# A GNN layer with a routed FFN: wider slot rows, 122-row writes, two row buffers and an unrolled stream

### What is the reference?

```python
x = x + relu(adj @ (item_feat @ W_item.T + b_item) + layernorm(x) @ W_user.T + b_user)   # x1, 10000 x 128, adj 10000 x 10000
h = layernorm(x)                                     # 10000 x 128
probs = softmax(h @ gate_w + gate_b)                 # 8 experts
idx, prb = argmax(probs), max(probs)
pos = (cumsum(one_hot(idx)) * one_hot(idx)).sum(-1) - 1
kept = pos < 1563                                    # capacity of an expert
y = relu(h @ w1[idx] + b1[idx]) @ w2[idx] + b2[idx]  # 128 -> 512 -> 128
x = x + nan_to_num(y * prb * kept)
```

### What was edited?

A slot row now holds x1, probability, token and the normalised row (258 values, 1032 bytes, in place of 132). The experts load each row once, into one of four buffers, transpose the normalised part directly, and add the result into the row in place; the normalisation on ScalarE, the second load and the separate result buffers go. Blocks have 122 rows and an expert 13 of them, in groups of 4, 3, 3 and 3. The rows to scatter have two buffers. x1 is stored for every block, without a branch, and earlier. VectorE takes the gate's sums one chunk later and the counts three chunks later. The adjacency has 8 buffers in place of 10, and the loops over blocks and scatters are unrolled.

```diff
-RAW = 10
+RAW = 8
-ROWS = 112
-BLOCKS = 14
+ROWS = 122
+BLOCKS = 13
-GROUPS = [4, 4, 3, 3]
+GROUPS = [4, 3, 3, 3]
-W = 132
-MEAN, RSTD, PROB, TOKEN = 128, 129, 130, 131
+PROB, TOKEN, XN, W = 128, 129, 130, 258
+NATS = 4
         def blocks(e, body):
-            body(0, 0)
-            body(1, 1)
-            with e.Fori(1, NB // 2) as i:
-                body(i * 2, 0)
-                body(i * 2 + 1, 1)
+            for u in range(NB):
+                body(u, u % 2)
-                    if c == 6 and not (type(u) is int and u < 2):
-                        store_x1(u - 2)
+                    if c == 20 and u >= 1:
+                        store_x1(u - 1)
             def store_x1(v):
-                wait_alone(sp, most_ready, v + 1)
-                sp.wait_ge(consts_in, 32)
-                most = sp.value_load(most_i[0:1, 0:1])
-                with sp.If(most > C):
-                    sp.dma_start(out_v[v], pay[:, :, 0:D]).then_inc(x1_stored, 16)
-                with sp.Else():
-                    sp.sem_inc(x1_stored, 16)
+                sp.wait_ge(x1_ready, v + 1)
+                sp.dma_start(out_v[v], pay[v % 2][:, :, 0:D]).then_inc(x1_stored[v % 2], 16)
             def add_x1(v, par):
-                if not (type(v) is int and v == 0):
-                    dve.wait_ge(scattered, v * (16 * TJ))
-                    dve.wait_ge(x1_stored, v * 16)
+                if v >= 2:
+                    dve.wait_ge(scattered[par], v // 2 * (16 * TJ))
+                    dve.wait_ge(x1_stored[par], v // 2 * 16)
             def norm_2(v):
-                nc.vector.tensor_copy(pay[:, :, MEAN], mv2[:, :, 0])
-                    last = nc.vector.tensor_scalar(xn2[:, j, :], pay[:, j, 0:D], ...
+                    last = nc.vector.tensor_scalar(pay[v % 2][:, j, XN:W], pay[v % 2][:, j, 0:D], ...
-                        if c == 24:
+                        if c == 25:
                             gate_shift(u - 1)
-                        if c == 32:
+                        if c == 35:
                             place(u - 1)
-                        if c == 33:
+                        if c == 36:
                             address(u - 1)
-                        if c == 34:
+                        if c == 37:
                             slots_of(u - 1)
-            with pool.Fori(0, NB) as v:
+            for v in range(NB):
                 scatter(v)
...
-            def load_x(e, q):
-                if at(e, 2):
-                    sp.wait_ge(xs_ready, e * G - G)
+            def load_x(e):
                 for g in range(G):
-                    load_rows(e, g, natx[q], natx_first if e == 0 and g == 0 else natx_full[q])
+                    if at(e, NATS):
+                        sp.wait_ge(written[e % NATS], (e // NATS) * (16 * BLOCKS))
...
+                    sp.dma_start(nat[e % NATS][:, GFIRST[g]:GFIRST[g] + GROUPS[g], :], rows_at(page, GROUPS[g])) ...
-            def load_r(e, q):
...
-            def normalise(e, q, g):
...
             def result(e, q, g):
-                if at(e, 1):
-                    dve.wait_ge(written[g], e * (16 * GROUPS[g]))
-                    row = natr[q][:, GFIRST[g] + k, :]
-                    last = nc.vector.scalar_tensor_tensor(out=res[g][:, k, :], in0=ps_o[b][:, k, :], ...
+                    row = nat[e % NATS][:, GFIRST[g] + k, :]
+                    last = nc.vector.scalar_tensor_tensor(out=row[:, 0:D], in0=ps_o[b][:, k, :], ...
             def turn_x(e, q, g):
-                pe.wait_ge(xs_ready, e * G + (g + 1))
+                    pe.wait_ge(nat_full[e % NATS], landed(e))
-                    last = nc.tensor.transpose(ps_x[:, k * ROWS:(k + 1) * ROWS], xs[q][:, GFIRST[g] + k, :],
+                    last = nc.tensor.transpose(ps_x[:, k * ROWS:(k + 1) * ROWS], nat[e % NATS][:, GFIRST[g] + k, XN:W],
```

More of the change, by code:

```diff
@@ L30 @@
 AHEAD = 2
-ROWS = 112
-BLOCKS = 14
+ROWS = 122
+BLOCKS = 13
 CP = ROWS * BLOCKS
-GROUPS = [4, 4, 3, 3]
-GFIRST = [0, 4, 8, 11]
+GROUPS = [4, 3, 3, 3]
+GFIRST = [0, 4, 7, 10]
 G = len(GROUPS)
@@ L47 @@
 EMPTY = E * REGION
-IDENT, TRI, ONES, REV, EOFF, TOK0, PBASE, PSTART, CONST_W = 0, 128, 256, 384, 416, 448, 452, 564, 676
+IDENT, TRI, ONES, REV, EOFF, TOK0, PBASE, PSTART, CONST_W = 0, 128, 256, 384, 416, 448, 452, 556, 660
 WIT, WUT, BITEM, ITREST, GATEW, GATEB, BUSER, B1, B2, WEIGHT_W = 0, 128, 256, 384, 400, 408, 440, 441, 473, 481
@@ L92, in stream @@
         a_lo = [sb(f"a_lo{i}", [P, CT * U], f32r) for i in range(SPLIT)]
-        early = sb("early", [P, 4 * CT * P])
+        early = sb("early", [P, max(4 * CT * P, max(GROUPS) * W)])
         itm = [early[:, i * CT * P:(i + 1) * CT * P] for i in range(4)]
@@ L110, in stream @@
         rstd1 = sb("rstd1", [TP, TJ])
+        rstd2 = sb("rstd2", [TP, TJ])
         xn1 = sb("xn1", [TP, TJ, D])
-        xn2 = sb("xn2", [TP, TJ, D])
         xn1t = sb("xn1t", [P, U])
@@ L131, in stream @@
         slot = sb("slot", [TP, TJ])
-        slot_i = sb("slot_i", [TP, TJ], i32)
+        slot_i = [sb(f"slot_i{i}", [TP, TJ], i32) for i in range(2)]
         tok = sb("tok", [TP, TJ])
-        most = sb("most", [TP, 1])
-        most_i = sb("most_i", [TP, 1], i32)
         tail_i = sb("tail_i", [1, E], i32)
@@ L155, in stream @@
         xn1_ready, xn1_turned, xn1t_ready = sem("xn1_ready"), sem("xn1_turned"), sem("xn1t_ready")
-        relu_ready, relu_turned, x1_ready, x1_stored = sem("relu_ready"), sem("relu_turned"), sem("x1_ready"), sem("x1_stored")
+        relu_ready, relu_turned, x1_ready = sem("relu_ready"), sem("relu_turned"), sem("x1_ready")
         st2_ready, mv2_ready, std2_ready, rstd2_ready = sem("st2_ready"), sem("mv2_ready"), sem("std2_ready"), sem("rstd2_ready")
@@ L160, in stream @@
         shifted_ready, exp_ready, rowsum_ready, counts_made = sem("shifted_ready"), sem("exp_ready"), sem("rowsum_ready"), sem("counts_made")
-        slots_ready, scattered = sem("slots_ready"), sem("scattered")
-        most_ready = sem("most_ready")
+        slots_ready, scattered = sem("slots_ready"), [sem(f"scattered{i}") for i in range(2)]
         placed, summed, set_up = sem("placed"), sem("summed"), sem("set_up")
@@ L243, in _ @@
             sp.dma_start(w2r_0[:], w2[0].rearrange("(f p) d -> p f d", p=P)).then_inc(w_first, 16)
-            store_x1(NB - 2)
+            store_x1(NB - 1)
             fill_tails()
-            store_x1(NB - 1)
             sp.wait_ge(empty_set, 16)
-            sp.wait_ge(x1_stored, 16 * NB)
             sp.wait_ge(w_first, 32)
@@ L408, in stats_2 @@
                 for j in range(TJ):
-                    last = nc.vector.bn_stats(st2[:, j, :], pay[:, j, 0:D])
+                    last = nc.vector.bn_stats(st2[:, j, :], pay[v % 2][:, j, 0:D])
                 last.then_inc(st2_ready, 1)
@@ L417, in norm_2 @@
                 dve.wait_ge(std2_ready, v + 1)
-                nc.vector.tensor_copy(pay[:, :, MEAN], mv2[:, :, 0])
-                nc.vector.reciprocal(pay[:, :, RSTD], std2[:]).then_inc(rstd2_ready, 1)
+                nc.vector.reciprocal(rstd2[:], std2[:]).then_inc(rstd2_ready, 1)
                 dve.wait_ge(rstd2_ready, v + 1)
@@ L423, in norm_2 @@
                 for j in range(TJ):
-                    last = nc.vector.tensor_scalar(xn2[:, j, :], pay[:, j, 0:D], mv2[:, j, 0:1], pay[:, j, RSTD:RSTD + 1],
+                    last = nc.vector.tensor_scalar(pay[v % 2][:, j, XN:W], pay[v % 2][:, j, 0:D], mv2[:, j, 0:1], rstd2[:, j:j + 1],
                                                    ALU.subtract, ALU.mult)
@@ L452, in softmax @@
                 step(v, nc.vector.tensor_tensor(prob[:], ex[:], wide(rsum[:]), ALU.mult))
-                step(v, nc.vector.reduce_max(pay[:, :, PROB], prob[:], AX))
+                step(v, nc.vector.reduce_max(pay[v % 2][:, :, PROB], prob[:], AX))
             def choose(v):
-                step(v, nc.vector.tensor_tensor(cand[:], prob[:], wide(pay[:, :, PROB]), ALU.is_equal))
+                step(v, nc.vector.tensor_tensor(cand[:], prob[:], wide(pay[v % 2][:, :, PROB]), ALU.is_equal))
                 step(v, nc.vector.tensor_tensor(cand[:], cand[:], cst[0:TP, REV:REV + TJ * E].rearrange("p (j e) -> p j e", e=E), ALU.mult))
@@ L484, in slots_of @@
             def slots_of(v):
-                nc.vector.tensor_copy(pay_i[:, :, TOKEN], tok[:])
+                nc.vector.tensor_copy(pay[v % 2][:].bitcast(i32)[:, :, TOKEN], tok[:])
                 nc.vector.tensor_scalar(tok[:], tok[:], float(U), None, ALU.add)
@@ L488, in slots_of @@
                 dve.wait_ge(placed, v + 1)
-                nc.vector.reduce_max(most[:], carry[:], AX)
                 nc.vector.reduce_sum(slot[:], where[:], AX).then_inc(summed, 1)
                 dve.wait_ge(summed, v + 1)
-                nc.vector.tensor_copy(slot_i[:], slot[:]).then_inc(slots_ready, 1)
-                nc.vector.tensor_copy(most_i[:], most[:]).then_inc(most_ready, 1)
+                nc.vector.tensor_copy(slot_i[v % 2][:], slot[:]).then_inc(slots_ready, 1)
```

(88 more changed lines are left out.)

16 lines of the change are left out of this document (1 added, 15 removed).

### What does the profiler show before the change?

How to read it: one execution, slowest core, us unless ns; L and a number is a source line. 1 busy time by engine, 2 the same in 40 slices (tenths; PEclk the granted TensorE clock), 3 DMA queues, 4 the chain that set the end, 5 groups by cost and what they waited for, 6 DMA issues and landing times. The chain is left out here.

```text
span 1461.0 us, 24192 instructions
## 1 busy us (share of the span) xinstructions
PE 1366.4 (94%) x6452; PEld 1127.6 (77%) x6452; DVE 1241.6 (85%) x2196; ACT 1057.0 (72%) x1353; POOL 273.9 (19%) x198
## 2 busy tenths in 40 slices
PE   7999999999999999999999999999999991899872
PEld 5778888888888888887888888888788881799862
DVE  6779999999999999998999999998999982698761
ACT  4667778778777777787777877877778761898850
POOL 0000210101101101101011011010110111188875
PEclk9999999999999999999999999999999995899995
DMA  8999999899999899899899989989989963555540
GB/s 291 288 332 385 353 324 400 336 338 388 332 371 362 325 390 342 329 394 325 328 375 332 403 332 348 385 326 370 350 330 397 338 253 79 145 163 144 157 115 12
DMA packets 177863, 448.82 MB, mean 307 GB/s; under 512 B 22943, under 2 KB 72165, under 8 KB 177780
## 3 DMA queue, kind: packets, MB, share of 16 engines
q1 hardware_dynamic: 167796, 439.95, 83.0%
q0 software_dynamic: 9984, 8.04, 1.9%
HBM read 428.26 MB, written 23.33 MB: 309 GB/s over the span
## 5 line engine op out<-in xcount | busy, mean ns | idle before, releaser
L266 ACT ACTIVATE a_hi<-raw 128x1000 fp32r<-128x1000 f32 x780 | 794.9, 1039 | 201.2 <-PE acc L586 170.2
L373 DVE TENSOR_TENSOR a_lo<-raw,a_hi 128x1000 fp32r<-128x1000 f32 x780 | 892.6, 1193 | 35.7 <-ACT a_hi L266 26.5
L584 PE MATMUL acc<-a_hi,h_hi 128*128 128x500 f32 x1580 | 638.2, 404 | 8.2 <-DVE a_lo L373 7.9
L586 PE MATMUL acc<-a_hi,h_lo 128*128 128x500 f32 x1580 | 614.6, 389 | 0.0
L585 PE MATMUL acc<-a_lo,h_hi 128*128 128x500 f32 x1580 | 613.4, 388 | 0.0
L584 PEld LDWEIGHTS acc<-a_hi,h_hi 128*128 128x128 f32 x1580 | 297.3, 188 | 82.8 <-DVE a_lo L373 24.5
L586 PEld LDWEIGHTS acc<-a_hi,h_lo 128*128 128x128 f32 x1580 | 296.9, 188 | 62.2
L585 PEld LDWEIGHTS acc<-a_lo,h_hi 128*128 128x128 f32 x1580 | 297.7, 188 | 57.8 <-issue 4.4
L659 POOL DMA_INDIRECT slots<-pay,slot_i x80 | 128.5, 1606 | 1005.0 <-DVE slot_i L492 875.4
L1050 POOL DMA_INDIRECT out<-res,natr x112 | 144.6, 1291 | 72.5 <-DVE res L938 46.3
L838 ACT ACTIVATE hr<-ps,wgt 128x336 f32<-128x336 f32 (+1 forms) x128 | 67.4, 606 | 6.9 <-PE ps L1002 6.4
(11 more groups left out here) (116 smaller groups left out, 908.7 us busy)
## 6 DMA issues: line engine op xcount, KB each, us to landing
raw<-adj_main SPq DMA_DIRECT2D x780, 500.0 KB, 6.6
xin<-x_in SPq DMA_DIRECT2D x20, 250.0 KB
early<-item_t SPq DMA_DIRECT2D x39, 128.0 KB, 3.1
natx<-slots SPq DMA_DIRECT2D x16, 231.0 KB, 2.9
natr<-slots SPq DMA_DIRECT2D x16, 231.0 KB, 3.1
y_all<-yt SPq DMA_DIRECT2D x16, 224.0 KB, 3.4
out<-pay SPq DMA_DIRECT2D x12, 250.0 KB
natx<-slots SPq DMA_DIRECT2D x16, 173.2 KB
```

Source lines behind the costliest of these rows:

```text
L266: nc.scalar.activation(a_hi[c % SPLIT][:, 0:tiles(c) * U], source(c), ACT.Copy).then_inc(hi_ready, 1)
L373: nc.vector.tensor_tensor(a_lo[c % SPLIT][:, 0:n], source(c), a_hi[c % SPLIT][:, 0:n].bitcast(f32), ALU.subtract).then_inc(lo_ready, 1)
L584: nc.tensor.matmul(acc[par][:], wh, hi, start=(t == 0), stop=False)
L586: last = nc.tensor.matmul(acc[par][:], wl, hi, start=False, stop=(t == KT))
```

### How fast was the old version?

| | before |
|---|---|
| median of 3 runs | 1464.29 us (1464.23 to 1465.41) |
| the profiled execution's own time | 1462.96 us |
| its span in the profile | 1461.0 us |
| last product of the stream / first product of an expert | about 1205 us / 1247.5 us |
| busy over the span: PE, DVE, ACT, POOL | 94%, 85%, 72%, 19% |
| indirect writes to slots, 125 rows each | 80, 1606 ns each |
| indirect writes to the output, 112 rows each | 112, 1291 ns each |
| normalising a block of rows on ACT (L867) | 112, 522 ns each, 47.5 us |
| moved by DMA | 448.82 MB, 307 GB/s over the span |

### What was expected?

It took TensorE to pace the stream and GpSimd's writes the expert stage. Sum: 1464 - 5 (stream) - 4 (between stages) - 6 (experts) = 1449 us; predicted 1450 us, between 1426 and 1474, with chance 0.66 faster.

### What happened to the run time?

New time over old: 1.212, so slower.

The changed kernel took 1775.49 us (1774.27 to 1776.97) against 1464.85 us in the same comparison: 1.212 times the time before, 95% interval 1.210 to 1.214. Its profile spans 1774.9 us, before 1461.0.

What follows compares the result with a forecast made beforehand.

Steps and rivals of the forecast that it cites:

- the removal of the second load of expert rows: Expert stage: with the normalisation and result buffers also gone, it frees TensorE, but the end stays with GpSimd.
- its only charge for transfers: Stream: 7 us for rows of twice the bytes, x1 stored in all blocks and two adjacency buffers fewer.
- a 122-row write 1.02 us: Expert stage, GpSimd: a write grows with its rows, from 0.94 us at 112 rows to 1.02 us at 122.
- its way to the other side: 122-row writes cost 1.20 us, giving +13 us, and the stream loses 10 us to loads: about 1478 us; slower 0.23.
- 12 us for the later counts: Stream, all 20 blocks: part of VectorE's 26.6 us wait for the counts reaches TensorE, 12 us taken back.
- The 4 us forecast: Between the stages: first transposes no longer wait for four normalisations, last block's store leaves the chain, -4 us.
- GpSimd's writes set the pace and the end: Expert stage: 14 writes of 19.02 us and 14 gaps of 0.3 us fill 23 us; GpSimd keeps the end.
- The 6 us forecast from 8 writes fewer: Expert stage: 104 writes for 112; the 8 gaps and a longer undisturbed tail save about 6 us.
- a longer undisturbed tail: End of the expert stage: together with the 8 gaps saved, part of the about 6 us gain.

### Why was the prediction wrong?

**The main cause: 122 partitions.** The step that failed is a term that was put at nothing. The prediction counted the removal of the second load of expert rows as pure gain and gave no cost to the fills and loads that are left; its only charge for transfers was 7 us in the stream, for fewer buffers, more stores and rows of twice the bytes. What the row count decides is how many DMA engines share a transfer. With 122 rows the fills ran on about two of the sixteen: 0.13 of the engines and 42 GB/s with the fills alone, against 0.84 and 234 GB/s during the fills (1206 to 1222 us) with 112 rows. Blocks of 128 rows in the changed kernel, and nothing else, gave 1445.7 us in place of 1775.5, and blocks of 112 rows 1442.5; blocks of 122 rows in the kernel before gave 1719.7 us. In the changed kernel 90.8 us were lost between the stages, where eight fills of 491.8 KB and the first load run almost alone, and 229.6 us in the expert stage. TensorE waited 327.3 us for rows in both, 114.8 us of it between the stages. With loads and fills split into 112 and 10 partitions, and the writes left at 122 rows, the kernel took 1488.9 us, so 287 us of the 333 us between 122 and 112 rows are the fills and loads.

The Trainium skill has the rule, in "DMA: Bandwidth & Descriptors", section "Why a DMA increments its semaphore by 16 and not by 1": the number of engines is the largest one up to 16 that divides the outermost count of both sides of the transfer. The runs agree: the fills of 122 rows ran on 0.15 of the engines (0.13 when alone), those of 124 rows on 0.27 at 82 GB/s, and with 120 rows the kernel took 1458.1 us.

**The price of a write.** The prediction gave a 122-row write 1.02 us, by its rows, and in its way to the other side 1.20 us, the price of the 125-row write. It measured 1.66 us at the shortest. The two known prices (112 rows 0.94 us, 125 rows 1.20 us) were read along the wrong axis. By rows per engine, with the rule of the largest divisor, the shortest writes come out in order, though no trace here shows how many engines an indirect write used:

| rows | rows per engine | shortest write, us |
|---|---|---|
| 32 | 2 | 0.88 |
| 112 | 7 | 0.94 |
| 128 | 8 | 0.97 |
| 120 | 8 | 0.99 |
| 125 | 25 | 1.19 |
| 124 | 31 | 1.31 |
| 122 | 61 | 1.66 |

From 112 to 122 rows that is (1.66 - 0.94) / 54 = 13 ns for each further row on an engine; by the same slope 32 rows come to 0.94 - 5 x 0.013 = 0.875 us, and 0.88 was measured. The shortest 125-row write took 1.19 us with 528-byte rows before and with 1032-byte rows after, so the bytes of a row don't show in it. With the loads mended by the split, the 104 writes of 122 rows still kept GpSimd busy for 191.3 us (144.6 us for 112 writes before), and the kernel took 1.6% longer than the kernel before.

**The stream: right in direction, too small.** The prediction took back 12 us for the later counts and charged 7 us for fewer buffers, wider rows and more stores. The charge does not show: in the version with 112 rows ten buffers again gave 1442.6 us, and eight stores fewer 1442.3, against 1442.5; the adjacency was waited for 6.7 us in 800 in the changed kernel where it had been 26.6. The counts were worth more: back at the old chunks, the 112-row version took 1458.8 us, 16 us more, and its stream ended at 1205.1 us, as before; the later chunks alone, in the kernel before, took 1455.5, 10 us less. So the stream gains 16 us with 112 rows (its last product at 1189.0, 1205.0 before), all of it only with the later counts; which part of the change adds the 6 us that the timing alone did not bring is open. In the changed kernel 9.5 us of the 16 were lost again (1198.5): its early fill of 122 partitions was issued at 108 us, the traffic sank to 52 GB/s, and TensorE stood still for 6.8 us until 128 us. With that fill split into 112 and 10 partitions the last product came at 1189.4 us.

**Between the stages: nothing gained.** The 4 us forecast for the normalisation and the store that leave the chain did not come even with 112 rows: from the stream's last product to the first transpose 38.0 us against 37.4. The normalisation is gone, but the eight fills, with rows twice as wide, were issued over 13.0 us in place of 8.9.

**The expert stage: the end was named rightly, the gain was not.** The prediction had GpSimd's writes set the pace and the end. That they set the end holds for the version with 112 rows: with half of them left out it took 1411.7 us, 31 us less. The pace in the middle is TensorE's there: it is busy 23.00 of 23 us, and with half of the writes it ended only 2.5 us earlier. The lighter work does let TensorE finish its results at 1401 us, 33 us earlier than before, but the span ends only 18.6 us earlier, 16 of which are the stream's. The 6 us forecast from 8 writes fewer don't follow from the prediction's own prices: 112 writes at 0.94 + 0.30 us are 138.9 us, 104 at 1.02 + 0.30 us 137.3 us, 1.6 us less; the rest was put on a longer undisturbed tail, without a row. Those are also prices of quiet writes, while the prediction's own 14 writes of 19.02 us took 1.36 us each. And fewer writes did not pay: 104 writes of 128 and 32 rows kept GpSimd busy as long (141.7 us) as 112 writes of 112 rows (141.2 us).

With 112 rows the time, 1442.5 us, lies inside the predicted 1426 to 1474 us, but by luck: the stream gave 16 us where 5 were forecast, the step between the stages lost 0.6 us where 4 were to be gained, and the expert stage gave 3.2 us.

### What carries over to other kernels?

Before changing a tile's row count, factor it: in these runs the outermost count of a plain transfer decided how many DMA engines carried it, and the price of an indirect write followed the same rule, so 112 or 128 and not 122, and where the number is forced, split off a part that divides well. When two shapes differ in price (125 rows 1.20 us, 112 rows 0.94), ask which quantity makes the difference before interpolating to a third. And look for the order of two small steps on the second-busiest engine: using a result three chunks later was worth 16 us here, and the version with 112-row blocks keeps that at 1442.5 us.

### What was not expected of the hardware?

- A slow transfer hurts others: one 491.8 KB fill on two engines early in the stream brought all traffic down to 52 GB/s from 112 to 116 us, where the kernel before moved 414 and the version with 112 rows 326. With the fill split into 112 and 10 partitions it was 315 GB/s, and TensorE did not stop. That the adjacency loads waited behind it for the same two engines fits, but no trace shows it.
- It also holds up the engine that issues it. Issuing one of the eight fills took SyncE 10.9 us in the median, and 0.32 us with 112 rows, so everything that SyncE issues next goes out later (shortest, median and longest in ns, with 122 and then with 112 rows):

```profile
L225 SPq DMA_DIRECT2D slots<-early x8: 343/10936/11238, 1214.1 to 1283.3; - x8
```

```profile
L225 SPq DMA_DIRECT2D slots<-early x8: 317/318/383, 1204.6 to 1217.3; - x8
```

- In the expert stage the granted clock fell with the idle time: 0.74 in the mean from 1500 to 1560 us with TensorE busy 31.85 of 60 us. With 112 rows it was 1.00 from 1296 to 1319 us, with TensorE busy throughout.
- Indirect writes of 112 rows took from 0.94 to 2.5 us in one kernel, and eight writes fewer saved nothing. What stretches them is open.
